# Marking spots of the routed rows one tile at a time, with 19 scatters ahead of the list

**Profile.** One profiled execution on the slowest core, in us unless ns is written; L12 is line 12 of the kernel. 1 busy time (PEld: TensorE's weight loads), 2 busy tenths in 40 slices (PEclk: granted clock), 3 DMA queues, 4 the chain that ended last, 5 costly groups with the idle time before them and its releaser, 6 DMA issues. The chain is left out here.

```text
span 946.5 us, 26108 instructions
## 1 busy us (share of the span) xinstructions
PE 843.4 (89%) x10839; PEld 744.8 (79%) x10839; DVE 547.3 (58%) x1689; ACT 385.1 (41%) x800; POOL 480.0 (51%) x585
## 2 busy tenths in 40 slices
PE   8579969999958789999999799988877799999996
PEld 6469969999947666787767676876666699999996
DVE  6845535555546774658485845473554366666662
ACT  5334423444314334265336542561353344444441
POOL 2779999255640002383228712883335344445667
PEclk9579988999979699999999999999989899999999
DMA  9843874444123010011001120111112644434544
GB/s 314 148 126 84 274 239 135 129 130 126 59 65 82 7 45 21 5 24 51 20 4 33 35 83 27 28 34 57 38 36 73 224 133 146 132 119 109 118 81 40
DMA packets 75474, 85.95 MB, mean 91 GB/s; under 512 B 9768, under 2 KB 62164, under 8 KB 74333
## 3 DMA queue, kind: packets, MB, share of 16 engines
q1 hardware_dynamic: 61148, 63.74, 22.7%
q0 software_dynamic: 14208, 20.55, 9.2%
HBM read 46.70 MB, written 34.01 MB: 85 GB/s over the span
## 5 line engine op out<-in xcount | busy, mean ns | idle before, releaser
L998 DVE TENSOR_TENSOR e_hid<-e_sg,e_pu 128x320 f32<-128x320 f32 x256 | 124.9, 488 | 171.4 <-ACT e_sg L939 156.6
L939 ACT ACTIVATE e_sg<-e_pg 128x320 f32<-128x320 f32 x256 | 112.0, 438 | 210.3 <-PE e_pg L896 210.2
L282 POOL DMA_INDIRECT queue<-wide_rows,slot x64 | 66.3, 1036 | 69.1 <-DVE slot L478 17.3
L894 PE MATMUL e_pg<-e_xlo,e_whi 128*128 128x320 f32 x256 | 96.8, 378 | 0.8 <-DVE e_xlo L961 0.8
L882 PE MATMUL e_po<-e_expert,e_hid 128*128 128x128 f32 x640 | 84.6, 276 | 1.3 <-DVE e_hid L998 1.3
L882 PE MATMUL e_po<-expert,e_hid 128*128 128x128 f32 x640 | 84.3, 274 | 0.0
L882 PEld LDWEIGHTS e_po<-e_expert,e_hid 128*128 128x128 f32 x640 | 80.7, 193 | 1.8 <-DVE e_hid L998 1.8
L882 PEld LDWEIGHTS e_po<-expert,e_hid 128*128 128x128 f32 x640 | 80.3, 191 | 0.1
L895 PE MATMUL e_pg<-e_xhi,e_wlo 128*128 128x320 f32 x256 | 79.9, 312 | 0.0
L896 PE MATMUL e_pu<-e_xhi,e_whi 128*128 128x320 f32 x256 | 79.7, 311 | 0.0
L896 PE MATMUL e_pg<-e_xhi,e_whi 128*128 128x320 f32 x256 | 79.5, 311 | 0.0
(11 more groups left out here) (361 smaller groups left out, 2115.1 us busy)
## 6 DMA issues: line engine op xcount, KB each, us to landing
expert<-wexp_in SPq DMA_DIRECT2D x14, 512.0 KB, 4.3
e_expert<-wexp_in SPq DMA_DIRECT2D x14, 512.0 KB, 4.0
line<-blank SPq DMA_DIRECT2D x3, 1310.0 KB, 6.4
e_xs<-queue SPq DMA_DIRECT2D x12, 327.5 KB, 4.8
e_xs<-line SPq DMA_DIRECT2D x6, 647.5 KB, 6.1
expert<-wexp_in SPq DMA_DIRECT2D x14, 256.0 KB, 2.7
e_expert<-wexp_in SPq DMA_DIRECT2D x14, 256.0 KB, 2.7
queue<-blank SPq DMA_DIRECT2D x2, 1310.0 KB, 9.8
```

What stands on the lines that cost most here:

```text
L282: pool.indirect_dma_start(io.queue, bass.IndirectOffsetOnAxis(ap=k.slot[:, j, 1:2], axis=0), k.xn[:, j, :], None, bounds_check=SLOTS - 1, ...
L894: pe.matmul(out, whi[par][:, i, fs], xlo[par][:, cols], start=True, stop=False)
L939: act.activation(sg[n % 2][:], pg[n % 2][:, 0:HALF], ACT.Silu).then_inc(silued, 1)
L998: dve.tensor_tensor(hid[q % 2][:, f, c * HALF:c * HALF + HALF], sg[n % 2][:], pu[n % 2][:, 0:HALF], ALU.mult).then_inc(hidden, 1)
```

**Timings so far.**

| what | value |
|---|---|
| time, median of 3 runs | 950.06 us (949.42 to 976.98) |
| the profiled execution | 948.38 us, span 946.5 us |
| PE busy | 843.4 us (89%) |
| DVE busy | 547.3 us (58%) |
| ACT busy | 385.1 us (41%) |
| POOL busy | 480.0 us (51%) |
| mean granted TensorE clock | 0.947 of full speed |

**Reference program.**

```python
def _moe_forward(x, gate_w, wi_gate, wi_up, wo):     # E = 8, TOP_K = 2, capacity 640
    router_probs = softmax(x_flat @ gate_w.T)
    top_k_probs, top_k_idx = top_k(router_probs, TOP_K)
    top_k_probs = top_k_probs / sum(top_k_probs)
    for k in range(TOP_K):
        eid, ew = top_k_idx[:, k], top_k_probs[:, k]
        onehot = (eid[:, None] == experts[None, :])
        pos = take_along_axis(cumsum(onehot, axis=0) - 1, eid)
        valid = pos < capacity
        disp = zeros((E, capacity, D)).at[eid, pos_c].add(where(valid, x_flat, 0))
        gate = silu(einsum('ecd,efd->ecf', disp, wi_gate))
        up = einsum('ecd,efd->ecf', disp, wi_up)
        expert_out = einsum('ecf,edf->ecd', gate * up, wo)
        out = out + where(valid, ew * expert_out[eid, pos_c], 0)

x = x + 0.5 * moe(layernorm(x))
x = x + attention(layernorm(x))
x = x + 0.5 * moe(layernorm(x))
```

**Change tried.** VectorE copies the row of lanes and the row of bases once to bfloat16. The marks of a group are then made tile by tile: eight comparisons with the tile's lane as a scalar, and for the bases sixteen instructions that compare with the tile's base and multiply by the row number or by the tile's first token at once. The multiplication used to be a step of its own over a group. 19 scatters stand ahead of the list, and the later ones are spread as 1, 2, 3, 3, 4 over the experts 3 to 7, where it was 0, 2, 2, 3, 3.

```diff
-EARLY = 22
+EARLY = 19
...
-def mark_spots(dve, link, k, g, base, lane, by_lane, by_base, spots, marked):
-
-    dve.tensor_tensor(by_lane, bc(k.spots[:, S_LANE:S_LANE + P].unsqueeze(1), [P, GRP, P]),
-                      bc(lane.unsqueeze(2), [P, GRP, P]), ALU.is_equal)
-    link(dve.tensor_tensor(by_base, bc(k.spots[:, S_BASE:S_BASE + NL].unsqueeze(1), [P, GRP, NL]),
-                           bc(base.unsqueeze(2), [P, GRP, NL]), ALU.is_equal))
-    dve.tensor_scalar(spots[:, :, 0, :], by_base, k.spots[:, S_ROW:S_ROW + 1], None, ALU.mult)
-    dve.tensor_tensor(spots[:, :, 1, :], by_base,
-                      bc(k.spots[:, S_TILE + g * GRP:S_TILE + (g + 1) * GRP].unsqueeze(2), [P, GRP, NL]),
-                      ALU.mult).then_inc(marked, 1)
+def mark_spots(dve, k, g, lines, base, lane, by_lane, spots, marked):
+
+    for j in range(GRP):
+        dve.tensor_scalar(by_lane[:, j, :], lines[:, S_LANE:S_LANE + P], lane[:, j:j + 1], None, ALU.is_equal)
+    for j in range(GRP):
+        tile = g * GRP + j
+        for n, number in enumerate((S_ROW, S_TILE + tile)):
+            last = dve.tensor_scalar(spots[:, j, n, :], lines[:, S_BASE:S_BASE + NL], base[:, j:j + 1],
+                                     k.spots[:, number:number + 1], ALU.is_equal, ALU.mult)
+    last.then_inc(marked, 1)
...
-        by_lane, by_base = sb("by_lane", [P, GRP, P], BF16), sb("by_base", [P, GRP, NL], BF16)
+        by_lane, lines = sb("by_lane", [P, GRP, P], BF16), sb("lines", [P, P + NL], BF16)
...
                 if not g:
                     dve.wait_ge(sgot, 16)
+                    link(dve.tensor_copy(lines[:], k.spots[:, 0:P + NL]))
                 find_spots(dve, link, place[:, own(g), 0], base[:], lane[:])
                 behind(dve, listed, g)
-                mark_spots(dve, link, k, g, base[:], lane[:], by_lane[:], by_base[:], spots[:], marked)
+                mark_spots(dve, k, g, lines[:], base[:], lane[:], by_lane[:], spots[:], marked)
...
-        SENT_WITH = (0, 0, 0, 0, 2, 2, 3, 3)
+        SENT_WITH = (0, 0, 0, 1, 2, 3, 3, 4)
```

**Estimate beforehand.** Until GpSimd holds the list of rows, VectorE was taken to set the time. The sum was 950.1 + 6.6 (later list) + 1 (moved scatters) = about 957.5 us, range 946 to 966.

**After the run.** The kernel now needs 0.95% more time.

| what | before | after |
|---|---|---|
| median time | 949.45 us (10 runs) | 957.91 us (10 runs) |
| ratio after / before | | 1.0095, 95% interval 1.0071 to 1.0120 |
| profiled execution | 948.38 us, span 946.5 | 956.19 us, span 954.1 |
| marks of the last group: from the first lane mark to the end of the last base mark | 2.5 us | 4.7 us |
| the list is written at | 50.46 us | 60.17 us |

The account below looks back on a forecast made before the run.

Parts of the forecast that it names:

- VectorE sets when the list of rows comes, and a late list moves everything behind it: Up to the list of rows, VectorE sets the time; GpSimd's gathers, which feed TensorE, wait for the list, about 6.6 us late.
- Almost without a pause: How VectorE was said to work until GpSimd holds the list of rows.
- Many short instructions with scalars from memory are slower than four long ones: VectorE's marks: 24 instructions at 0.17 us take 4.1 us for 2.5, 1.6 us more a group, 6.4 us in four groups.
- this term of the sum: Marks and copy on VectorE: 6.4 us for four groups plus 0.2 us for the copy, so the list about 6.6 us late.
- 1 us more from two moved scatters ahead of expert 7's gathers: On GpSimd, two moved scatters of 2.1 us each precede the last first-choice gathers; partly hidden in a wait, 1 us at the end.
- The total: The whole kernel's forecast time: 950.1 + 6.6 + 1 = about 957.5 us.
- the opposite case: The kernel gets faster: the list comes 2.2 us early, GpSimd is ready for it, and the kernel ends at 948 us.
- The strongest way to the other side: VectorE's marks: scalars from memory cost nothing, short 16-bit rows 0.08 us each; a group takes 1.9 us, kernel ends at 948.

**Why the prediction was right, and where it was not.**

The main cause of the slower kernel is the new marking on VectorE, above all its sixteen base instructions of a group. With the new marks and the old order of scatters the kernel took 957.77 us against 947.30 for the kernel before beside it, a ratio of 1.0102; the whole change has 1.0095 (957.91 against 949.45). With the old marks and the moved scatters it took 944.97. Of a group's 2.0 us, the eight lane instructions have 0.17 (1.31 for 1.14) and the sixteen base instructions 1.88 (3.20 for 1.32).

**VectorE sets when the list of rows comes, and a late list moves everything behind it.** This held. The marks of a group went from 2.5 to 4.5 us, the list came at 60.17 us and not at 50.46, and GpSimd, whose scatters were done at 48.67, stood idle for 11.96 us. It is only in such a place that two microseconds a group are worth eight at the end: VectorE is busy 58% of the span, but in the changed kernel 36.3 of the 40 us from 20 to 60. ("Almost without a pause" fits from there on; in the first 20 us it was busy for only 12.2 before and 11.3 after.)

**Many short instructions with scalars from memory are slower than four long ones.** The direction held, the size was too small. The prediction took a two-scalar operation on 128 fp32 elements (0.28 us each) as the nearest one, and put each of the 24 at 0.17. Measured by the distance of starts, the eight lane marks cost 0.164 us and the sixteen base marks 0.20. The groups so lost 2.0 us each and not 1.6. The copy to 16 bits, put at 0.2 us, took from 26.82 to 27.33, 0.5 us. Marks and copy come to 8.6 us, where 6.6 were forecast: this term of the sum was mis-sized by 2. One average price for both kinds hid what the second scalar costs: with the tile's number as a constant in the instruction, a base mark cost 0.14 us and not 0.20, so the second scalar read from memory costs 0.06 us. What the first one costs was not measured. The 16-bit rows did what they were for: with one scalar, 128 elements cost 0.164 us and 40 elements 0.14, so 88 elements cost about 0.025 us, and the elements are nearly nothing of the price. What is left, about 0.13 us, is the start of an instruction with its first scalar, and 24 of them.

The Trainium skill, in "VectorE: DVE Perf Modes", section "The perf-mode tier table", states that a tensor-scalar operation on 16-bit data in SBUF runs at up to four results a cycle. The trace agrees, by an estimate: 88 elements more in 0.025 us are 3.7 a cycle at the 0.96 GHz that the page gives. The same page, section "The TRN2 errata", says of a fixed latency between instructions that many small tiles pay it per tile. The 0.14 us for 40 elements fit that; no run here shows how much of them is this latency.

**1 us more from two moved scatters ahead of expert 7's gathers.** This step failed as it was told. With the scatters moved alone the kernel was 2.3 us faster (ratio 0.9965, 0.9939 to 0.9992). Beside the new marks the move made no difference that the runs can tell (ratio 1.0095, 1.0071 to 1.0120, with it, and 1.0102, 1.0063 to 1.0141, without it), so an effect of 1 us there is neither shown nor excluded. The prediction took one wait, 7.55 us for the rows of expert 7, as fixed in its place. But the two scatters stand ahead of expert 6's gathers too, and the wait went to expert 6 (7.13 us); expert 7 then had its rows in time. The zero fills of a buffer for the second mixture, transfers of 1.3 MB that go out as TensorE gets from one expert to the next, then fell on expert 6's gathers and no longer on expert 7's. With the fills moved out of these experts the same move of scatters made the kernel 3.5 us slower (950.13 against 946.64): the cost was real, but mostly hidden under the one long wait that is there with or without it.

Why the move was a gain of 2.3 us with the fills in place is not settled. In the profiled executions it cost 1.5 us from expert 4 to expert 8 (60.00 for 58.46), near the 1 us forecast, and what was gained came ahead of that: the list was 0.6 us earlier, and from the list to the rows of expert 3 it took 33.8 us for 35.3. With the new marks and no moved scatters that stretch took 33.9, so it does not need the move; it may go with the execution. The spans differ by 1.4 us (945.1 against 946.5).

**The total** was met (957.5 forecast, 957.91 measured) partly by luck, as errors cancelled. The terms add up to 957.7. Marks and copy cost 2 us more than forecast and the moved scatters, as far as can be told, less. On the way from the list to expert 8 something was also given back. In the profiled executions the list was 9.7 us late, of which 1.1 was there before any mark (the first one-hot rows of group 1 started at 25.70 and not at 24.59, and a third execution with the same marks had 24.19, so it goes with the execution). From the list to the rows of expert 3 the changed kernel took 34.3 us where the old one took 35.3 (the fourth gather came 4.65 us after the list and not 5.26), and from expert 5 to expert 8 it took 45.4 where it had taken 46.4. The range, 946 to 966, was wide enough to hold the opposite case too, 948.

**The strongest way to the other side**, scalars that cost nothing and 0.08 us for an instruction, is refuted by the distance from one instruction's start to the next: even with one scalar and 40 elements it was 0.14 us.

**What to carry to other kernels.**

Price a VectorE instruction as a start (here about 0.13 us with one scalar from memory), plus 0.06 us for a second scalar from memory, plus its elements. At 40 elements the fast 16-bit rate saves next to nothing, and three whole-group instructions, two of them with a broadcast operand, won by 1.32 to 3.20 us; at 128 elements it was nearly even, 1.14 to 1.31. A number that is the same in all partitions belongs in the instruction. Before work is moved ahead of a wait, ask what else makes that wait: here it was in part a fill with no hurry, and the same move went with a gain of 2.3 us beside it, not explained in full, and cost 3.5 us without it.

**What the runs showed of the hardware.**

One instruction ran at two speeds with the same shape, types and inputs. The step at L321 of the old marking, which multiplies the marked bases of a group by the row number, took on 128x320 bf16 0.474 to 0.482 us in all four groups before, and 0.303 to 0.304 in all four with the lanes cut into tiles; with only the scatters moved it took 0.47 to 0.48 in three groups and 0.30 in the last, in the same program of VectorE. These are the tile's instructions in that last kernel, with shortest, middle and longest duration in ns:

```profile
L321 DVE TENSOR_SCALAR r_spots<-r_by_base,spots x4: 303/474/482, 28.3 to 48.4; 128x320 bf16<-128x320 bf16 x4
```

What decides between the two was not tried, but the traces point to GpSimd. In the kernel before and in the one with only the scatters moved, each slow one started while GpSimd was at a scatter, 0.55 us or more after the scatter's start; the one fast one started at 48.40, when GpSimd had been idle since 45.76. With the lanes cut into tiles, two of the four starts (28.47 and 35.14) fell into the gap between two scatters, and the other two into the first or last 0.13 us of one. It was 0.17 us a group, as much as the lane marks lost.

A long wait of TensorE costs more than its length. Before, TensorE stood idle for 7.55 us until 141.73; its granted clock was then 0.50 (1.2 GHz) until 146.0, 0.88 from 146 to 150 and 1.00 (2.4 GHz) after that. From the rows of expert 7 to those of expert 8 it took 14.57 us, where it takes 12.07 between experts without a wait (109.89 to 121.96). With the fills away and the scatters moved there were two waits, and both stretches behind them were long: 13.86 us, with the second wait left out, and 14.88. With the whole change, where the long wait was at expert 6, it was 13.88. So a wait that goes to another expert takes this with it, and two waits of some 4.6 us pay it twice.
